# A graph layer with max aggregation: bias and ReLU moved from the h table to the transposed node maxima, fewer h tiles ahead of the sort's later levels, loads on two queues

## What was changed

The h tiles are stored as x @ fc_w, without bias and ReLU, so that the third matmul of a tile (L407) is gone. Since values can now be negative, the restart of a running maximum adds -2^126 where it multiplied by zero, and the carries across partitions likewise. Bias and ReLU are applied in the tail, when the transposed node maxima are copied out of PSUM: two activations with a per-partition bias replace one copy. The maximum over edges commutes with both, as they don't decrease and the bias is the same for all edges. TensorE does 25 h tiles ahead of level 11 instead of 30, and four in each level instead of three. The dst load goes to ScalarE's queue, src and dst are loaded in two parts of partitions, the second x group is loaded before wm and the bias, and TensorE starts on consts and fc_w while ScalarE waits for wm and the bias.

```diff
--- before.py
+++ after.py
@@ -55,8 +55,10 @@
 HG = 5
 GROUPS = NT // HG
 AHEAD = NT - 2 * BODIES
-LOOPED = 6
-PER_LEVEL = -(-(NT - LOOPED * HG) // (LOGN - LOGW))
+LOOPED = 4
+FIRST_TILES = (LOOPED + 1) * HG
+PER_LEVEL = -(-(NT - FIRST_TILES) // (LOGN - LOGW))
+LOW = float(2.0 ** 126)
 NORM_AFTER = [[], [], [0], [1, 2], [3, 4]]
 EPS = 1e-5
 
...
@@ -254,14 +257,14 @@
         FIX_DONE = CARRIED + 2
         CNT_DONE = 19
         SAME_DECODED = 6
-        DECODED = 19 + LATE
+        DECODED = 20 + LATE
 
         block = ctx.enter_context(nc.Block())
 
         @block.sync
         def _(sp):
-            sp.dma_start(src_in[0:NP, :], src.rearrange("(p c) -> p c", c=EC)).then_inc(s_src, 16)
-            sp.dma_start(dst_in[0:NP, :], dst.rearrange("(p c) -> p c", c=EC)).then_inc(s_dst, 16)
+            for part in PARTS:
+                sp.dma_start(src_in[part, :], src.rearrange("(p c) -> p c", c=EC)[part, :]).then_inc(s_src, 16)
             sp.dma_start(cst[:, :], consts).then_inc(s_consts, 16)
 
             def load_x(g):
@@ -269,11 +272,11 @@
                     sp.dma_start(xg[g % 2][part, :, :], x_tiles[part, g * HG:(g + 1) * HG, :]).then_inc(s_x[g % 2], 16)
 
             load_x(0)
-            sp.dma_start(w_cat[:, :, 0:D], fc_w.rearrange("(c p) n -> p c n", c=DC)).then_inc(s_weights, 16)
+            sp.dma_start(w_cat[:, :, 0:D], fc_w.rearrange("(c p) n -> p c n", c=DC)).then_inc(s_fc_w, 16)
+            load_x(1)
             sp.dma_start(w_cat[:, :, D:2 * D], wm[0:D, :].rearrange("(c p) n -> p c n", c=DC)).then_inc(s_weights, 16)
             sp.dma_start(w2[:, :, :], wm[D:2 * D, :].rearrange("(c p) n -> p c n", c=DC)).then_inc(s_weights, 16)
-            sp.dma_start(bias[:, :], fc_b.rearrange("(a n) -> a n", a=1)).then_inc(s_weights, 16)
-            load_x(1)
+            sp.dma_start(bias[:, :], fc_b.rearrange("(c p) -> p c", p=P), allow_slow_non_contiguous=True).then_inc(s_weights, 16)
 
             sp.wait_ge(s_acc, 1)
             for h in range(2):
@@ -345,7 +348,7 @@
         def _(pool):
 
             pool.wait_ge(s_consts, 16)
-            pool.wait_ge(s_weights, 64)
+            pool.wait_ge(s_weights, 48)
             for c in range(DC):
                 diag = w_cat[:, c, D + c * P:D + (c + 1) * P]
                 pool.tensor_tensor(diag, diag, ident, ALU.add)
@@ -403,8 +406,9 @@
                 pe.wait_ge(s_xt_c, g * HG + j + 3)
                 pe.wait_ge(s_h, g * HG + j + 1)
                 for c in range(DC):
-                    pe.matmul(mm_ps[0:NP, slot, 0:D], xt[:, slot, c, 0:NP], w_cat[:, c, 0:D], start=(c == 0), stop=False)
-                pe.matmul(mm_ps[0:NP, slot, 0:D], ones[0:1, 0:NP], bias[0:1, :], start=False, stop=True).then_inc(s_mm, 1)
+                    ins = pe.matmul(mm_ps[0:NP, slot, 0:D], xt[:, slot, c, 0:NP], w_cat[:, c, 0:D],
+                                    start=(c == 0), stop=(c == DC - 1))
+                ins.then_inc(s_mm, 1)
 
             turn(*tiles[0])
             for n, tile in enumerate(tiles):
@@ -429,14 +433,14 @@
                 if j == 0 and not (isinstance(g, int) and g < 2):
 
                     act.wait_ge(s_h_st[s], 16 * (g - s))
-                act.activation(hg[s][0:NP, j, :], mm_ps[0:NP, (s * HG + j) % 2, 0:D], ACT.Relu).then_inc(s_h, 1)
+                act.copy(hg[s][0:NP, j, :], mm_ps[0:NP, (s * HG + j) % 2, 0:D]).then_inc(s_h, 1)
 
         def group_tiles(g, s):
             return [(g, s, j) for j in range(HG)]
 
         def level_tiles(k):
 
-            ahead = LOOPED * HG + PER_LEVEL * (k - LOGW - 1)
+            ahead = FIRST_TILES + PER_LEVEL * (k - LOGW - 1)
             return [(n // HG, n // HG % 2, n % HG) for n in range(ahead, min(NT, ahead + PER_LEVEL))]
 
 
@@ -450,12 +454,14 @@
 
         @block.tensor
         def _(pe):
-            pe.wait_ge(s_wcat, 1)
+            pe.wait_ge(s_consts, 16)
+            pe.wait_ge(s_fc_w, 16)
             for s in range(2):
                 h_products(pe, group_tiles(s, s))
             with pe.Fori(1, LOOPED // 2) as b:
                 for s in range(2):
                     h_products(pe, group_tiles(2 * b + s, s))
+            h_products(pe, group_tiles(LOOPED, LOOPED % 2))
             for k in range(LOGW + 1, LOGN + 1):
 
                 for n, b in enumerate((4, 5, 6, 7, 0, 1, 2, 3)):
@@ -494,6 +500,7 @@
                 ins.then_inc(s_b_mm, 1)
 
 
+            pe.wait_ge(s_wcat, 1)
             pe.wait_ge(s_h, 2 + NT)
             for n in range(AHEAD):
                 turn_base(n, n % 2)
@@ -575,16 +582,20 @@
 
         @block.scalar
         def _(act):
+            for part in PARTS:
+                act.dma_start(dst_in[part, :], dst.rearrange("(p c) -> p c", c=EC)[part, :]).then_inc(s_dst, 16)
             act.sem_inc(s_xt_c, 2)
             act.sem_inc(s_h, 2)
             act.sem_inc(s_b_copied, 2)
             act.sem_inc(s_base, 2)
             act.sem_inc(s_at_c, 2)
+            act.wait_ge(s_weights, 48)
             for s in range(2):
                 h_evacuate(act, group_tiles(s, s))
             with act.Fori(1, LOOPED // 2) as b:
                 for s in range(2):
                     h_evacuate(act, group_tiles(2 * b + s, s))
+            h_evacuate(act, group_tiles(LOOPED, LOOPED % 2))
             for k in range(LOGW + 1, LOGN + 1):
                 for n, h in enumerate((1, 0)):
 
@@ -606,7 +617,7 @@
                 return act.copy(nbr_now[:, h, :], nbr[:, bass.ds(t, HR)])
 
             def stage_same(h, t):
-                return act.copy(same_now[:, h, :], same[:, bass.ds(t, HR)])
+                return act.mul(same_now[:, h, :], other[:, bass.ds(t, HR)], -LOW)
 
 
             def base_tile(n, slot):
@@ -651,7 +662,12 @@
             def tail_group(g, s, warm):
 
                 for j in range(HG):
-                    copy_turned(act, s_at, s_at_c, g * HG + j, (s * HG + j) % 2)
+                    n, slot = g * HG + j, (s * HG + j) % 2
+                    act.wait_ge(s_at, n + 1)
+                    for c in range(DC):
+                        ins = act.activation(xt[:, slot, c, 0:NP], xt_ps[:, slot, c * P:c * P + NP], ACT.Relu,
+                                             bias=bias[:, c:c + 1])
+                    ins.then_inc(s_at_c, 1)
                     if j == 3 and warm > 0:
                         deviation(g - 1, 1 - s)
                     if warm > 1:
@@ -676,17 +692,17 @@
             dve.sem_inc(s_sum, HG)
             for h in range(2):
                 dve.sem_inc(s_tab_end[h], 16)
-            dve.memset(state, 0.0).then_inc(s_acc, 1)
+            dve.memset(state, -LOW).then_inc(s_acc, 1)
 
 
             dve.memset(keys[1], PAD_KEY)
             dve.memset(keys[0][:, EC:W], PAD_KEY).then_inc(s_sort, 1)
             dve.wait_ge(s_sort, 1)
-            dve.wait_ge(s_src, 16)
+            dve.wait_ge(s_src, 32)
             dve.tensor_scalar(key_bits[0:NP, 0:EC], src_in[0:NP, :], DST_BITS, MARK, ALU.logical_shift_left,
                               ALU.bitwise_or).then_inc(s_sort, 1)
             dve.wait_ge(s_sort, 2)
-            dve.wait_ge(s_dst, 16)
+            dve.wait_ge(s_dst, 32)
             dve.tensor_tensor(key_bits[0:NP, 0:EC], key_bits[0:NP, 0:EC], dst_in[0:NP, :], ALU.bitwise_or).then_inc(s_sort, 1)
             dve.wait_ge(s_sort, 3)
             dve.wait_ge(s_consts, 16)
@@ -799,9 +815,9 @@
             dve.wait_ge(s_srt, 32)
             link(dve.tensor_scalar(seg[:, :], bits, DST_BITS, None, ALU.logical_shift_right))
             link(dve.tensor_scalar(nbr[:, 2 * HR:], bits[:, 2 * HR + 1:], (1 << DST_BITS) - 1, None, ALU.bitwise_and))
-            link(dve.tensor_tensor(same[:, :], seg[:, 1:], seg[:, 0:ROUNDS], ALU.is_equal))
-            link(dve.tensor_copy(col[:, CONT:CONT + 1], same[:, 0:1]))
-            link(dve.memset(same[:, 0:1], 0.0))
+            link(dve.tensor_tensor(other[:, :], seg[:, 1:], seg[:, 0:ROUNDS], ALU.not_equal))
+            link(dve.tensor_scalar(col[:, CONT:CONT + 1], other[:, 0:1], 0.0, None, ALU.is_equal))
+            link(dve.memset(other[:, 0:1], 1.0))
 
             link(dve.tensor_scalar(node_f, seg[:, 1:], float(-SEG0), None, ALU.add))
             link(dve.tensor_scalar(node_t, node_f, 1.0 / NT, -(NT - 1) / (2.0 * NT), ALU.mult, ALU.add))
...
@@ -892,7 +909,7 @@
                         slot = h * HR + r
                         dve.scalar_tensor_tensor(out=runmax[:, slot, :], in0=runmax[:, slot - 1 if slot else 2 * HR - 1, :],
                                                  scalar=same_now[:, h, r:r + 1], in1=ring[:, slot, :],
-                                                 op0=ALU.mult, op1=ALU.max).then_inc(s_acc, 1)
+                                                 op0=ALU.add, op1=ALU.max).then_inc(s_acc, 1)
 
             with dve.Fori(0, BODIES - 1) as i:
                 for h in range(2):
@@ -905,18 +922,18 @@
                 rows = runmax[:, 2 * HR - LATE + n, :]
                 ends_here = col[:, ENDS_AT + n:ENDS_AT + n + 1]
```

(26 more changed lines are left out.)

## The computation

```python
def layer(x, src, dst, fc_w, fc_b, wm):      # x 6250 x 256, 100000 edges, fc_w 256 x 256, wm 512 x 256
    neighbors = x[dst]
    neighbors_repr = relu(neighbors @ fc_w + fc_b)
    aggregated = segment_max(neighbors_repr, src, num_segments=6250)
    aggregated = maximum(aggregated, 0.0)
    concat = concatenate([x, aggregated], axis=1)
    return concat @ wm
out = layernorm(x + layer(...))              # over the last axis, eps 1e-5
```

## Baseline

| | us |
|---|---|
| median of three runs | 1447.52 (1447.5 to 1450.52) |
| span of the profiled execution | 1442.4 |
| PE busy in it (matmul) | 436.4 (30%) |
| DVE (VectorE) busy | 798.8 (55%) |
| ACT (ScalarE) busy | 156.2 (11%) |
| POOL (GpSimd) busy | 885.6 (61%) |
| gathers of L364, 782 of them, busy | 835.1 |

### One profiled run, no edit

One profiled execution on the slowest core, in us unless ns is written; L12 is line 12 of the kernel. 1 busy time (PEld: TensorE's weight loads), 2 busy tenths in 40 slices (PEclk: granted clock), 3 DMA queues, 4 the chain that ended last, 5 costly groups with the idle time before them and its releaser, 6 DMA issues. The chain is left out here.

```text
span 1442.4 us, 10213 instructions
## 1 busy us (share of the span) xinstructions
PE 436.4 (30%) x1903; PEld 269.3 (19%) x1903; DVE 798.8 (55%) x1639; ACT 156.2 (11%) x450; POOL 885.6 (61%) x841
## 2 busy tenths in 40 slices
PE   4998756521111212121211112121211111120296
PEld 2554433310010101010100101010101001010175
DVE  6913999855454545545454545455454545455465
ACT  1222222100000000000000000000000000000056
POOL 0000000177777777777777777777777777777574
PEclk9999555555555555555555555555555555555599
DMA  3222110256566565656565665656565655655556
GB/s 89 71 71 72 36 36 18 75 180 206 186 200 200 195 205 188 203 191 205 184 203 183 206 199 189 208 194 200 194 204 183 204 196 190 202 191 195 169 159 190
DMA packets 79707, 240.50 MB, mean 167 GB/s; under 512 B 17822, under 2 KB 24971, under 8 KB 79691
## 3 DMA queue, kind: packets, MB, share of 16 engines
q0 software_dynamic: 39984, 109.24, 26.4%
q1 hardware_dynamic: 39706, 131.09, 25.2%
HBM read 124.30 MB, written 115.95 MB: 167 GB/s over the span
## 5 line engine op out<-in xcount | busy, mean ns | idle before, releaser
L364 POOL DMA_INDIRECT ring<-h_rows,nbr_now x782 | 835.1, 1068 | 500.0 <-ACT nbr_now L606 262.1
L893 DVE SCALAR_TENSOR_TENSOR runmax<-runmax,same_now,ring 128x256 f32<-128x256 f32 x782 | 381.0, 487 | 523.0 <-DMA ring<-h_rows,nbr_now 501.6
L512 PE MATMUL tp<-hot_i,hot_p 128*128 128x50 bf16 x782 | 40.9, 218 | 820.0 <-DVE hot_i L870 820.0
L512 PEld LDWEIGHTS tp<-hot_i,hot_p 128*128 128x128 bf16 x782 | 34.8, 119 | 852.2 <-DVE hot_i L870 852.2
L868 DVE TENSOR_TENSOR hot_p<-iota,node_p 128x2176 bf16<-128x2176 bf16 x46 | 111.4, 2422 | 4.9 <-issue 4.3
L492 PE MATMUL mm_ps<-w_cat,xt 128*125 128x256 f32 x200 | 103.5, 671 | 23.0 <-ACT xt L417 23.0
L697 DVE TENSOR_TENSOR ring<-ring 128x256 f32<-128x256 f32 (+5 forms) x238 | 105.1, 442 | 3.5
L698 DVE TENSOR_TENSOR ring<-ring 128x256 f32<-128x256 f32 (+5 forms) x238 | 104.5, 439 | 0.0
L406 PE MATMUL mm_ps<-w_cat,xt 128*125 128x256 f32 x200 | 93.9, 620 | 0.6
L417 ACT COPY xt<-xt_ps 128x250 f32<-128x250 f32 x150 | 55.3, 369 | 349.6 <-PE xt_ps L388 300.3
L606 ACT COPY nbr_now<-nbr 128x17 int32 (+1 forms) x46 | 9.4, 207 | 643.2 <-DVE runmax L893 643.2
(11 more groups left out here) (109 smaller groups left out, 364.0 us busy)
## 6 DMA issues: line engine op xcount, KB each, us to landing
running_max<-runmax SPq DMA_DIRECT2D x92, 640.0 KB
running_max<-runmax SPq DMA_DIRECT2D x46, 512.0 KB
running_max<-runmax SPq DMA_DIRECT2D x46, 384.0 KB, 3.1
ring<-h_rows,nbr_now POOLq DMA_INDIRECT x782, 2.9
x_again<-in_x SPq DMA_DIRECT2D x50, 125.0 KB
runmax<-in_x SPq DMA_DIRECT2D x10, 560.0 KB
h_rows<-runmax SPq DMA_DIRECT2D x10, 560.0 KB
out_y<-base SPq DMA_DIRECT2D x10, 560.0 KB
```

Of the source, the lines that this page charges most:

```text
L364: pool.indirect_dma_start(ring[:, h * HR + r, :], None, h_dram, bass.IndirectOffsetOnAxis(ap=nbr_now[:, h, r:r + 1], axis=0)).then_inc(s_r ...
L512: ins = pe.matmul(cnt_ps, hot_p[:, h, r, :], hot_i[:, h, r, :], start=False, stop=False, skip_group_check=True)
L893: dve.scalar_tensor_tensor(out=runmax[:, slot, :], in0=runmax[:, slot - 1 if slot else 2 * HR - 1, :], scalar=same_now[:, h, r:r + 1], in1 ...
```

## Timing with the edit

Faster: a run takes 4.0% less time than it did.

The changed kernel takes 1390.63 us (1389.11 to 1391.44, four runs) against 1448.10 us (1447.5 to 1450.52): 0.9599 of the time before, 95% interval 0.9585 to 0.9612, or 57.5 us less. The span of the profiled execution fell from 1442.4 to 1388.2 us, and busy matmul time from 436.4 to 340.6 us.

What follows compares the result with a forecast made beforehand. TensorE's h tiles were taken to hold VectorE up ahead of level 11, VectorE to bound the levels. 1447.5 - 45 + 3 = 1405 us; with 1396 given somewhat under half, it predicted 1402 us, range 1392 to 1412.

Steps and rivals of the forecast that it cites:

- TensorE holds VectorE up ahead of level 11, and most of the wait of 51.77 us can go: Ahead of level 11, VectorE idles 51.77 us until 129.02 us while TensorE works through thirty h tiles; 45 us gained.
- Without the bias matmul a group of five tiles takes 17.8 - 5.7 = 12.1 us, the five groups ahead of level 11 end at 81 us, VectorE resumes at 84: h tiles ahead of level 11: five bias matmuls of 1.14 us saved per group; VectorE resumes at 84 instead of 129.
- the sum of 1405: Whole kernel: 1447.5 us, less 45 gained ahead of level 11, plus 3 lost in the tail, gives 1405 us.
- TensorE may speed up without it, as in the tail: h tile matmuls may speed up from 1.91 to 1.03 us for four, ending before the sort; chance somewhat under half.
- If TensorE does speed up, 1396 us: Whole kernel: h tiles end before the sort, only VectorE's own path remains, 1396 us; chance somewhat under half.
- VectorE is ready 4.5 us sooner by the new loads, but TensorE hides it: Start: VectorE no longer waits 4.20 us for dst, so is ready some 4.5 us sooner, but TensorE remains the later.
- Four tiles in a level are no longer than three before: Sort levels: four tiles at 2.4 us are no longer than three at 3.5, so VectorE keeps bounding the levels.
- Two biased ReLUs for one copy cost some 3 us in the tail: Tail: ScalarE does two biased ReLUs per tile in place of one 0.37 us copy; perhaps 3 us lost.
- ReLU and square root might need different tables, 1.28 us a load in every group: Tail, ScalarE: table loads twice in each of ten groups, 25.6 + about 25 us lost, 1453 us; slower given 0.03.

## Looking back

### Why the direction was right and the size was too small

**The cause.** The one-row bias matmul (its contraction is over one row) kept TensorE at the lower of its two rates all through the thirty h tiles ahead of level 11. With it they filled the time from 19.5 to 126 us, at 1.91 to 2.07 us for the four product matmuls of a tile, and VectorE, ready to go on with the sort at 77.3 us, stood idle for 51.77 us. In the changed kernel the rate doubles about 6 us after the first product, 25 tiles are done at 52.6 us, and VectorE never waits for them. With a one-row matmul of zeros put back into the changed kernel, it took 1432.0 us; with the same matmul at 128 rows, 1389.8 us. In the kernel before, giving the bias matmul 128 rows, 127 of them zero, brought 1446.0 down to 1394.6 us, and taking it out brought 1445.3 down to 1393.4 us. So nearly nine tenths of the 57.5 us come from that one matmul; some 5 us more come from the new loads.

**The forecast**, 1402 us with a range of 1392 to 1412, missed the measured 1390.6 us by 1.4 us at the low end.

- *TensorE holds VectorE up ahead of level 11, and most of the wait of 51.77 us can go.* Right, and it went whole: 56.5 us are gained up to that point with the new loads, where the forecast had 45.
- *Without the bias matmul a group of five tiles takes 17.8 - 5.7 = 12.1 us, the five groups ahead of level 11 end at 81 us, VectorE resumes at 84.* This is the step that failed: the term for the time of a tile. It took the bias matmul's own 1.14 us out and left all else at the slow rate. A group takes 7.0 us (24.73 to 52.55 us for four groups), and VectorE resumes at 72.5. Those 11.5 us are most of the 14 by which the sum of 1405 was too high. (The start was put too late as well: the first product began at 16.27 us, and the sum let the tiles begin at 20.5.)
- *TensorE may speed up without it, as in the tail.* Right, and the row that showed it was in hand: in the tail's products, which have no bias matmul, four matmuls went from 1.91 to 1.03 us. It was given under half, though the kernel before held both sides of the comparison: over 100 us of busy TensorE with the one-row matmul that stayed slow, and some 5 us without it that became fast.
- *If TensorE does speed up, 1396 us.* Still 5 us too high. Wait and loads taken off 1447.5 us leave 1391.2; 3 us charged to the tail, which lost none, make 1394.2, and some 2 us on top have no term. At the end of the sort it missed 1.9 us: ScalarE copies the indices of the first gathers behind base tiles in its queue, at 280.38 us in the kernel before although they were ready at 278.4; after the change ScalarE has nothing ahead of them.
- *VectorE is ready 4.5 us sooner by the new loads, but TensorE hides it.* The 4.5 us were right (4.8), the hiding wrong. With the old loads put back into the changed kernel the first gather started 4.8 us later, and the kernel took 1395.4 us.
- *Four tiles in a level are no longer than three before.* Right, and not needed: with thirty tiles ahead and three in a level as before, all else as changed, the kernel took 1387.4 us, 0.9606 of the time before against 0.9599.
- *Two biased ReLUs for one copy cost some 3 us in the tail.* Too much. From its first gather to the end the tail takes 77.7 us against 77.5, and 77.8 us in the kernel before with the 128-row bias, which has the old tail. ScalarE now stands in the chain that ended last (0.9% and 0.6% of the span, about 21 us, of `ACT base` and `ACT xt`), where gathers had a larger share before, but the tail is no longer for it:

The chain of waits of the changed kernel, shares of the span by line (before: `DMA ring<-running_max,node_at` 1.8%, `POOL ring L382` 0.9%):

```profile
by line: issue 0.9%; ACT base L659 0.9%; DMA ring<-running_max,node_at 0.8%; PE mm_ps L562 0.8%; POOL ring L367 0.6%; ACT xt L668 0.6%; PE xt_ps L553 0.4%; POOL ring L385 0.3%; PE bp L562 0.2%; PE tp L562 0.2%; DMA ring<-h_rows,nbr_now 0.2%
```

- *ReLU and square root might need different tables, 1.28 us a load in every group.* They don't here: ReLU and square root alternate in the new tail, and after the load at the first square root there is none between them. ScalarE's groups of the changed kernel hold two loads in all, as before:

```profile
L668 ACT ACTIVATE xt<-xt_ps,bias 128x125 f32<-128x125 f32 x100 | 30.6, 363 | 35.2 <-PE xt_ps L553 35.1
...
L651 ACT ACTIVATE std<-mv,eps 125x5 f32 (+1 forms) x10 | 3.0, 298 | 0.0
L421 ACT ACT_TABLE_LOAD x1 | 1.3, 1283 | 12.5 <-PE xt_ps L391 12.5
L651 ACT ACT_TABLE_LOAD x1 | 1.3, 1283 | 0.0
```

### What to carry to other kernels

Where TensorE bounds a stage, compare the time of the same matmul in that stage with its shortest time elsewhere in the trace before pricing a matmul that goes away: if it is double, ask what keeps the rate down, as the removed instruction may be worth far more than its own time. A bias product over one row in every tile is such a suspect; the bias as a per-partition operand of a copy that is made anyway, or the same product with its other rows zero, cured it here. And once the longest wait is gone, price what it hid: 4.8 us of loads counted in full only because TensorE no longer came last.

### What the runs showed of the hardware

TensorE stayed at the lower rate through the thirty tiles, though it was busy nearly all the time, and the profile's granted clock doesn't tell. These are rows of the windows view: stretch; its length; busy time and instructions of TensorE, its weight loads, VectorE, ScalarE and GpSimd; granted clock; DMA share; GB/s. First the kernel before, then the changed one.

```profile
20.00:60.00 40.00, 39.87 (x92) 22.23 (x91) 38.81 (x72) 8.68 (x23) 0.00 (x0) 1.00 0.20 58
77.30:129.10 51.80, 50.07 (x114) 27.75 (x114) 0.08 (x1) 12.00 (x32) 0.00 (x0) 1.00 0.23 67
```

```profile
40.00:52.00 12.00, 9.97 (x53) 7.91 (x51) 11.66 (x21) 5.63 (x17) 0.00 (x0) 1.00 0.70 200
```

In 40 us of the kernel before TensorE was busy for 39.87 us and issued 92 matmuls, 2.3 a microsecond; the changed one issued 4.4 a microsecond and was busy for less of the time. Both rows say 1.00. In the tail of the kernel before the same view does tell the two levels (1.2 and 2.4 GHz) apart:

```profile
1370.00:1372.00 2.00, 2.00 (x7) 1.53 (x6) 0.42 (x1) 0.24 (x2) 1.70 (x2) 0.50 0.42 113
1375.00:1380.00 5.00, 5.00 (x30) 4.29 (x29) 3.91 (x15) 1.82 (x5) 3.78 (x5) 1.00 0.37 105
```

Four matmuls of 256 columns take 1.91 us in the first stretch and 1.03 us in the second. By these durations the h tiles ahead of level 11, at 1.91 to 2.07 us, ran at 1.2 GHz. The granted clock reads 1.00 from the start of the profile until it first falls, at about 142 us in the kernel before and 56 us in the changed one, so over that opening stretch it has to be checked against the durations.

A one-row matmul does not always keep the rate down. In the kernel before, the transposes of level 11, with all 128 rows, come between the thirtieth tile and the next three (127.39 to 133.54 us), and the rate rises while these three run with their bias matmuls in place:

```profile
133.54 2.00 PE L406 MATMUL mm_ps<-w_cat,xt 128*125 128x256 f32 x4
135.47 0.69 PE L407 MATMUL mm_ps<-bias,cst 1*125 1x256 f32 x2
136.10 0.44 PE L388 MATMUL xt_ps<-cst,runmax 125*128 125x125 f32 x2
136.37 1.03 PE L406 MATMUL mm_ps<-w_cat,xt 128*125 128x256 f32 x4
```

The same happened in two later levels (four matmuls in 1.03 us at 173.88 and 194.58 us), while the tiles of the four others stayed at 1.91 to 2.07. So what is shown is that the rate did not rise in an unbroken run of over 100 us of tiles with a one-row matmul in each.

The Trainium skill, "TensorE: Matmul & The Clock Gate", Part 1, says that "the default state is throttled, and activity releases the throttle". The rise at 22 us in the changed kernel, after about 6 us of dense matmuls of 125 and 128 rows, agrees. In the kernel before, 100 us of nearly full busy time did not bring the rise, and the same tiles with 128 rows in the third matmul had it about 3 us after their first product. How many rows between 1 and 128 suffice was not tried, and why the rows decide it is not shown. The same page warns, under "Seeing it yourself", that the clock's trace events have been unreliable; the 1.00 over slow matmuls fits that warning, and why the profile reads so is not shown.
